# Score, value and state products in smaller TensorE tiles, 192 keys for each half of the queries

**Trace summary.** How to read it: one execution, slowest core, us unless ns; L and a number is a source line. 1 busy time by engine, 2 the same in 40 slices (tenths; PEclk the granted TensorE clock), 3 DMA queues, 4 the chain that set the end, 5 groups by cost and what they waited for, 6 DMA issues and landing times.

```text
span 2073.2 us, 44250 instructions
## 1 busy us (share of the span) xinstructions
PE 1951.6 (94%) x14464; PEld 1432.1 (69%) x14464; DVE 1599.4 (77%) x4864; ACT 1004.6 (48%) x2519; POOL 627.1 (30%) x896
## 2 busy tenths in 40 slices
PE   6999999999999999999999999999999999999996
PEld 4576765787667876577765777667776678766785
DVE  6976699577995679957799567996689866898664
ACT  2346344564355533555436454355543555535543
POOL 3432233222332223322233222432123322243220
PEclk9999999999999999999999999999999999999998
DMA  6010110010000100001000011000110001100010
GB/s 216 1 35 24 36 33 6 30 45 26 23 13 24 46 30 20 13 24 48 28 19 13 24 49 34 13 22 15 50 34 12 23 14 52 32 12 24 12 47 22
DMA packets 58756, 64.52 MB, mean 31 GB/s; under 512 B 15996, under 2 KB 41104, under 8 KB 58512
## 3 DMA queue, kind: packets, MB, share of 16 engines
q1 hardware_dynamic: 53904, 57.24, 8.4%
q10 hardware_dynamic: 4608, 4.20, 0.6%
HBM read 19.43 MB, written 4.19 MB: 11 GB/s over the span
## 4 chain that ended last, share of the span: by engine, by line
PE 43%; issue 26%; DVE 12%; POOL 8%; DMA 2%; SPq 1%; ACT 1%; POOLq 0%; DVEq 0%; ACTq 0%
PE psum L911 6%; PE psum L822 6%; PE psum L925 6%; PE psum L845 5%; PE psum L889 3%; PE psum L880 3%; PE psum L812 3%; PE psum L863 2%; DMA row<-X 2%; POOL zz L506 2%; PE psum L829 2%; POOL qT L511 1%; POOL rstd L414 1%; DVE big L964 1%; PE psum L917 1%
## 5 line engine op out<-in xcount | busy, mean ns | idle before, releaser
L414 POOL TENSOR_TENSOR rstd<-ve,mhalf 128x1 f32<-128x1 f32 x192 | 117.3, 611 | 695.6 <-DVE ve L956 375.9
L911 PE MATMUL psum<-hT,w 128*128 128x128 f32 x2560 | 324.8, 278 | 2.1 <-ACT hT L537 1.8
L911 PEld LDWEIGHTS psum<-hT,w 128*128 128x128 f32 x2560 | 304.4, 192 | 26.0 <-issue 20.9
L537 ACT ACTIVATE big<-big,gr 128x256 f32<-128x256 f32 (+1 forms) x512 | 294.1, 577 | 56.3 <-DVE gr L1144 56.0
L506 POOL TENSOR_TENSOR zz<-zz,mhalf 128x16 f32<-128x16 f32 x64 | 186.3, 2911 | 177.3 <-DVE zz L1098 177.3
L822 PE MATMUL psum<-wqkv,hT 128*128 128x512 f32 x512 | 232.5, 597 | 0.0
L1138 DVE CUSTOM_DVE_ANT_0 big<-psum,band 128x256 f32<-128x256 f32 (+1 forms) x512 | 187.1, 402 | 14.0 <-issue 13.3
L925 PE MATMUL psum<-w,big 128*128 128x256 f32 (+1 forms) x768 | 190.9, 391 | 0.8 <-DVE big L1197 0.8
L537 ACT ACTIVATE hT<-psum 128x256 f32<-128x256 f32 x128 | 49.2, 384 | 291.0 <-PE psum L803 127.3
L537 ACT ACTIVATE big<-psum 128x512 f32<-128x512 f32 (+2 forms) x192 | 136.0, 717 | 111.3 <-PE psum L822 108.6
L537 ACT ACTIVATE big<-psum,b1g 128x128 f32<-128x128 f32 (+1 forms) x384 | 111.8, 368 | 146.5 <-PE psum L911 93.8
(11 more groups left out here) (140 smaller groups left out, 3683.4 us busy)
## 6 DMA issues: line engine op xcount, KB each, us to landing
K<-K SPq DMA_DIRECT2D x64, 256.0 KB, 2.4
V<-V SPq DMA_DIRECT2D x64, 256.0 KB, 2.5
K<-x SPq DMA_DIRECT2D x32, 128.0 KB, 2.1
x<-x SPq DMA_DIRECT2D x32, 128.0 KB, 2.4
out<-V ACTq DMA_DIRECT2D x32, 128.0 KB, 1.7
hT<-X SPq DMA_DIRECT2D x64, 56.0 KB, 1.9
wqkv<-wqkv SPq DMA_DIRECT2D x2, 1536.0 KB
w<-w SPq DMA_DIRECT2D x2, 1364.0 KB
```

The costliest lines, as they stand in the source:

```text
L414: g.tensor_tensor(rstd[u][:, :], ve[u][:, :], mhalf[:, 0:1], ALU.pow).then_inc(*I(u, name))
L537: return nc.scalar.activation(out_, in_, func, **kw)
L911: ins = mm(S[:, c + n * P:c + (n + 1) * P], w1_s[l][:, k, o + j * P:o + (j + 1) * P], hT[u][:, k, 1:P + 1], start=k == 0, stop=k == KD - 1)
```

**Old kernel.**

| | before |
|---|---|
| time, median of 3 (lowest to highest) | 2076.86 us (2074.66 to 2077.59) |
| the profiled execution's own time, and its span | 2074.95 us, 2073.2 us |
| granted TensorE clock | 0.984 |
| PE busy, instructions | 1951.6 us (94%), 14464 |
| PEld busy | 1432.1 us (69%) |
| DVE busy | 1599.4 us (77%) |
| ACT busy | 1004.6 us (48%) |
| POOL busy | 627.1 us (30%) |
| chain that ended last, by engine | PE 43%, issue 26%, DVE 12%, POOL 8%, DMA 2% |

**Task.**

```
scores, attention of one layer (per sequence; HEADS 8, DIM_HEAD 64, WINDOW 128):
    q, k = l2norm(q) * qs, l2norm(k) * ksc;  q, k = rotary_xpos(q, k)
    sim = einsum('bhwid,bhwjd->bhwij', bq * 8.0, look_around(bk))   # keys: previous window and own one
    mask = (i < j) | (i > j + WINDOW) | (j == -1)
    attn = softmax(where(mask, -max, sim));  out = einsum('bhwij,bhwjd->bhwid', attn, bv)
    x = x + out @ wo;  h = layernorm(shift_token(x)) * lg + lb;  h = h @ w1 + b1
    a, g = split(h, 2);  x = x + (a * gelu(g)) @ w2 + b2
linear attention ahead of the layers (16 heads of 16):
    Wc = cumsum(W * R / Gc) * Gc        # W = K outer V, per head a 16 x 16 state
    O1 = einsum('blhd,blhde->blhe', Q, Wc);  E = V[1:] - O1[:-1]
    W2 = cumsum(K2 outer E);  O2 = einsum('blhd,blhde->blhe', Qm, W2)
    out = (O1 + O2) @ c_proj_w.T
whole: x = x + layernorm(linear_attention(layernorm(x)));  x = x + layernorm(two_layers(layernorm(x)))
```

**Change tried.** The scores of a head become four 64x64 tiles: each half of the queries meets 128 keys and then the 64 other keys that it can see, 192 in place of 256 columns; a small product is put ahead of each score stage. Mask, exponent and sums go over 192 columns; the mask has one form for first chunks and one for others, and is made on VectorE at the start. The probabilities of the 128 keys are transposed in two steps of four heads, the 64-key tails in a step `pt` of their own, by products with the identity in 64x64 tiles. The value products are taken for each half of the queries. The state product computes only 32x32 blocks; VectorE copies them out of PSUM, and GpSimd spreads them over the heads and adds them to the state. The copies of ScalarE, the buffers and the step names follow, and the turn order (`PERIOD`, `BEGIN`) of all engines is new.

```diff
 PREV = (0, 2)
-WINDOW = (slice(0, 2), slice(1, 3))
-OWN_HALF = (1, 0)
+SEEN = P + P // 2
 
 
...
-        def seen(u, l, first):
-
-            if first:
-                return slice(OWN, OWN + 1), slice(OWN_HALF[l], OWN_HALF[l] + 1)
-            return WINDOW[l], slice(0, 2)
+        QUERIES = (slice(0, HALF), slice(HALF, P))
+
+        def seen_by(l, half):
+
+            whole, part = (PREV[l], OWN) if half == 0 else (OWN, PREV[l])
+            return whole, (part, QUERIES[half])
+
+        def probabilities(u):
+            return big[u].rearrange("p (h n) -> p h n", h=AH)[:, :, 0:SEEN]
 
...
+            def grow_state(u, state, n):
+                pool.wait_ge(dve_done[u], at(dve_done, u, f"dS{n}"))
+                if n == 2:
+                    pool.wait_ge(pool_done[u], at(pool_done, u, "S1"))
+                spread = KTf[u].rearrange("p (t c a e) -> p t c a e", t=LT, c=LPT // 2, a=2)
+                for t in range(LT):
+                    ins = g.tensor_tensor(
+                        spread[:, t], dS[n - 1][u].rearrange("p (t a e) -> p t a e", t=LT, a=2)[
+                            :, t, None, :, :].to_broadcast([P, LPT // 2, 2, LD]),
+                        head1[:, :].rearrange("p (c a) -> p c a", a=2)[:, :, :, None].to_broadcast(
+                            [P, LPT // 2, 2, LD]), ALU.mult)
+                ins.then_inc(*I(u, f"E{n}"))
+                pool.wait_ge(pool_done[u], at(pool_done, u, f"E{n}"))
+                st = state[u][:, :, :].rearrange("p t n -> p (t n)")
+                g.tensor_tensor(st, st, KTf[u], ALU.add).then_inc(*I(u, f"S{n}"))
 
             def column(dst, src, n):
...
             def outer(u, k_tok):
 
                 for t in range(LT):
-                    ins = mm(psum[u][:, BANK + t * P:BANK + (t + 1) * P], k_tok[u][:, t * P:(t + 1) * P],
-                             values[u][:, t * LPT // 2:(t + 1) * LPT // 2, :, :], start=True, stop=True)
+                    for j in range(LPT // 2):
+                        ins = mm(psum[u][j * PAIR:(j + 1) * PAIR, BANK + t * PAIR:BANK + (t + 1) * PAIR],
+                                 k_tok[u][:, t * P + j * PAIR:t * P + (j + 1) * PAIR],
+                                 values[u][:, t * LPT // 2 + j, :, :], start=True, stop=True)
                 return ins
 
...
-                    slots, keys = seen(u, l, prog.first[u])
+
+                    def tile_scores(n, i, r, half, slot, keys, c0):
+                        rows, q = slice(r * AD, (r + 1) * AD), QUERIES[half]
+                        c0 += r * BANK + n * 2 * P
+                        return mm(S[q, c0:c0 + keys.stop - keys.start], qrT[u][rows, i, q],
+                                  K[u][rows, slot, i, keys], start=True, stop=True)
+
+                    mm(S[0:QUAD, 0:1], qrT[u][:, PAIRS[s][0], 0:QUAD], K[u][:, OWN, PAIRS[s][0], 0:1],
+                       start=True, stop=True)
                     for n, i in enumerate(PAIRS[s]):
-                        for r in range(2):
-                            rows = slice(r * AD, (r + 1) * AD)
-                            c0 = r * BANK + n * 2 * P
-                            ins = mm(S[:, c0 + P * keys.start:c0 + P * keys.stop], qrT[u][rows, i, :],
-                                     K[u][rows, slots, i, :], start=True, stop=True)
+                        for half in range(2):
+                            if not (prog.first[u] and half == 0):
+                                for r in range(2):
+                                    ins = tile_scores(n, i, r, half, seen_by(l, half)[0], slice(0, P), 0)
+                    for n, i in enumerate(PAIRS[s]):
+                        for half in range(2):
+                            if not (prog.first[u] and half == 1):
+                                for r in range(2):
+                                    ins = tile_scores(n, i, r, half, *seen_by(l, half)[1], P)
                     ins.then_inc(*I(u, f"{s}_{l}"))
                     yield
-                elif s in ("p0", "p1", "p2", "p3"):
+                elif s in ("p0", "p1"):
 
                     i = int(s[1])
-                    pe.wait_ge(act_done[u], at(act_done, u, f"e{i}_{l}"))
-                    if i < 2:
+                    pe.wait_ge(act_done[u], at(act_done, u, f"e{2 * i + 1}_{l}"))
+                    if i == 0:
                         pe.wait_ge(dve_done[u], at(dve_done, u, f"m3_{l}"))
-                    else:
-                        out_of_bank = act_done if i == 2 else dve_done
-                        pe.wait_ge(out_of_bank[u], at(out_of_bank, u, f"p{i - 2}_{l}"))
-                    keys = seen(u, l, prog.first[u])[1]
-                    for h in range(2):
-                        for n in range(keys.start, keys.stop):
-                            c0 = (i % 2) * BANK + (2 * h + n) * P
-                            p0 = 512 * i + (2 * h + n) * P
-                            ins = tr(S[:, c0:c0 + P], big[u][:, p0:p0 + P], ident[:, :])
+                    for h in range(AH // 2):
+                        ins = tr(S[:, i * BANK + h * P:i * BANK + (h + 1) * P],
+                                 probabilities(u)[:, i * AH // 2 + h, 0:P], ident[:, :])
                     ins.then_inc(*I(u, f"{s}_{l}"))
                     yield
+                elif s == "pt":
+
+                    pe.wait_ge(act_done[u], at(act_done, u, f"p0_{l}"))
+                    pe.wait_ge(dve_done[u], at(dve_done, u, f"p1_{l}"))
+                    for h in range(AH):
+                        for half, q in enumerate(QUERIES):
+                            c0 = half * BANK + h * HALF
+                            if h == half == 0:
+                                mm(S[q, 0:HALF], probabilities(u)[:, 0, P:SEEN], ident[:, q], start=True, stop=True)
+                                continue
+                            ins = mm(S[q, c0:c0 + HALF], probabilities(u)[q, h, P:SEEN], ident[q, q],
+                                     start=True, stop=True)
+                    ins.then_inc(*I(u, f"pt_{l}"))
+                    yield
                 elif s == "rdT":
-                    pe.wait_ge(dve_done[u], at(dve_done, u, f"p3_{l}"))
+                    pe.wait_ge(dve_done[u], at(dve_done, u, f"pt_{l}"))
                     pe.wait_ge(pool_done[u], at(pool_done, u, f"rdb_{l}"))
                     for t in range(AT):
                         ins = tr(S[:, BANK + t * P:BANK + (t + 1) * P], rdb[u][:, t * P:(t + 1) * P], ident[:, :])
                     ins.then_inc(*I(u, f"rdT_{l}"))
                     yield
                 elif s == "av":
-                    pe.wait_ge(act_done[u], at(act_done, u, f"p2_{l}"))
-                    slots, keys = seen(u, l, prog.first[u])
+                    pe.wait_ge(act_done[u], at(act_done, u, f"pt_{l}"))
+
+                    def values_by(h, half, slot, keys, p, start, stop):
+                        t, r = divmod(h, 2)
+                        c0 = half * BANK + t * HALF
+                        return mm(S[r * AD:(r + 1) * AD, c0:c0 + HALF], V[u][keys, slot, h * AD:(h + 1) * AD],
+                                  big[u][keys, 256 * h + p:256 * h + p + HALF], start=start, stop=stop,
+                                  skip_group_check=True)
+                    for half in range(2):
+                        if half == 1:
+                            pe.wait_ge(act_done[u], at(act_done, u, f"rdT_{l}"))
+                        if not (prog.first[u] and half == 0):
+                            for h in range(AH):
+                                ins = values_by(h, half, seen_by(l, half)[0], slice(0, P), half * HALF, h < 2,
+                                                prog.first[u])
                     for t in range(AT):
-                        for n in range(keys.start, keys.stop):
-                            for r in range(2):
-                                h = 2 * t + r
-                                ins = mm(S[r * AD:(r + 1) * AD, t * P:(t + 1) * P],
-                                         V[u][:, WINDOW[l].start + n, h * AD:(h + 1) * AD],
-                                         big[u][:, 256 * h + n * P:256 * h + (n + 1) * P],
-                                         start=n == keys.start, stop=n == keys.stop - 1)
+                        for half in range(2):
+                            if not (prog.first[u] and half == 1):
+                                for h in (2 * t, 2 * t + 1):
+                                    ins = values_by(h, half, *seen_by(l, half)[1], P, prog.first[u] and t == 0, True)
...
-            def grow_state(u, state, n):
-
-                ds = psum[u][:, BANK:BANK + D].rearrange("p (t h e) -> p t h e", t=LT, h=LPT)
-                v.tensor_tensor(tmp[u].rearrange("p (t h e) -> p t h e", t=LT, h=LPT), ds,
-                                head1[:, None, :, None].to_broadcast([P, LT, LPT, LD]),
-                                ALU.mult).then_inc(*I(u, f"dS{n}"))
```

(107 more changed lines are left out.)

11 lines of the change are left out of this document (6 added, 5 removed), and 12 rows, old and new, of tables (BEGIN, DVE_STEPS).

**Forecast.** TensorE was taken to bound the kernel (busy 1951.6 of 2073.2 us). Attention +25 and state products -10 gave +15 us; weight loads could add 50, waits might give 10 back; forecast 2090 us, range 2000 to 2150.

**Effect.** Run time went up by 2.1%.

| | before | after |
|---|---|---|
| time, median (lowest to highest) | 2076.81 us (2074.66 to 2077.59), 4 runs | 2119.51 us (2117.26 to 2120.62), 4 runs |
| ratio, 95% interval | | 1.0211 [1.0194, 1.0227] |
| span of the profiled execution | 2073.2 us | 2116.9 us |
| granted TensorE clock | 0.984 | 0.983 |
| PE busy, matmul instructions | 1951.6 us, 14464 | 1975.0 us, 21824 |

The change made the kernel 42.7 us slower. The mean granted clock is the same, so it doesn't explain this difference. TensorE is busy 23.4 us longer and not busy 20.3 us longer. From the page of the changed kernel: busy times, one of the two instruction queues, the chain that ended last by engine.

The account below looks back on a forecast made before the run.

Parts of the forecast that it names:

- 10 us off TensorE's waits: TensorE's waits for other engines: the new turn order may take 10 us off them.
- Attention, 36 ns for every small instruction and +25 us: Attention's 164 small instructions per full chunk of a layer, at 36 ns each: 0.44 us more, +25 us over 56.
- State products, -10 us: State products on TensorE: from 256 at 182 ns (46.6 us) to 1024 at 36 ns (36.9 us), -10 us.
- Load-bound value products, +50 us more: Halved value products, and score tiles likewise: bound by weight loads, 56 ns per 64 columns; could add 50 us more.
- The other side, 25 ns an instruction and 1990 us: Attention's tiles with 64 columns or fewer moving run near 25 ns, chunk 1.4 us less, kernel near 1990 us; faster: 0.39.

**Why the prediction was wrong.**

The prediction said slower, by 13 us (2090 us); measured was slower by 42.7 us (2119.51 against 2076.81 us), inside the stated range of 2000 to 2150 us. The side was right and the size was not.

**Main cause of the measured time.** The attention's smaller products, in the turn order that came with them. With scores, mask, exponent, transposes and value products put back as before, and all else of the change kept, the kernel took 2085.98 us instead of 2119.51: 33.5 of the 42.7 us. TensorE's busy time fell from 1975.0 to 1938.3 us with it. Part of this is how the products meet the loop of TensorE's program: with the loop's branch moved behind a long product the changed kernel took 2107.86 us, and with attention put back as well 2088.66, which leaves 19.2 us for the products themselves. The rest, some 14 us, needs both the short products and the branch placed just after them; at most 13 us of the 33.5 go with a lower granted clock (0.983 against 0.989, an estimate from the two clocks and spans).

**The step that failed: 10 us off TensorE's waits.** The prediction took the waits as a gain from the new turn order, with no row behind it. The time in which TensorE is not busy rose by 20.3 us instead (121.6 to 141.9), so this term alone is off by 30 us, as much as the whole forecast was. Runs one step apart divide it. With the state products alone in tiles, in the old turn order, it rose by 15.9 us, as TensorE had 24.7 us less to do and waited for its neighbours instead. The new turn order with the work on GpSimd added 7.6 us of it and 11.4 us of busy time, and the attention's products took 3.2 us off it.

Told by time, the new turn order cost 18.3 us: 2085.98 us with the old attention products and state tiles, against 2067.68 us with state tiles in the old order. The work handed to GpSimd isn't the reason by itself, as taking it back to VectorE in the new order made 2119.35 us; which of the new order's places costs it stays open.

**The loop's branch.** The prediction never looked at where it fell. The new turn order put it behind 32 short products. TensorE then issued nothing for 2.9 to 3.2 us in each of five passes (0.7 to 0.9 us before), and the second product of the feed-forward, w2, took 4.5 to 5.8 us behind it instead of 3.05. The granted clock was at its lower level, 1.2 GHz, for all or part of that product (0.50 to 0.68 on the mean), after TensorE had stood idle. Moving the branch by one turn gave 11.7 us back, though in the pass at 1022 us the lower clock then stood a few microseconds later, behind another wait. A stall at the branch is what one would expect by the Trainium skill, "Runtime: NRT & Kernel Launch", section "Instruction fetch mechanics", where a taken branch out of the fetched window waits for its target; the trace agrees that the stall stands at the branch, and three packets of the instruction queues move in the stretch from 1024 to 1028 us, around it, but no run separated the fetch from other costs of a branch.

**Attention, 36 ns for every small instruction and +25 us.** The price held on average: the 9600 tiled instructions of scores, tails and values took 326.7 us of TensorE in their groups, 34 ns each (44.6 ns for 64x64 tiles with 128 moving columns, 27.8 and 23.1 with 64, 38.0 for the tails, 36.6 for 128x64). The other 384, the full-height products at the head of each score stage and of the tails, show 112 and 164 ns in their groups, 49.6 us instead of 13.8. That isn't their own price as far as it was tried: a second small product in every score stage raised TensorE's busy time by 8.6 us, 34 ns an instruction, where its group showed 25.9 us. What the sum left out is the 8 first chunk-layers: they go from 40 to 108 instructions each, at the same prices 9 us more (an estimate), so that the prediction's own working gives +33 and not +25 us. Measured were 36.7 us of busy time, and 19.2 to 33.5 us of time. In the Trainium skill, "TensorEngine Tiling (Array Packing)", section "Restrictions and Gotchas", transpose mode of fp32 is said to be excluded by column tiling. No run tried a tiled transpose; in the trace the tails are products with the identity, two instructions each, 1920 for 960 tails, where a transpose of 128x128 is one.

**State products, -10 us.** By the rows they gave -26.7 us (1024 instructions at 19.4 ns, not 36). Alone in the kernel before they made it 7.8 us faster (2067.68 us), because 16 of the 25 us that TensorE gained came back as waits for VectorE and others. So the -10 us nearly came true in time, but by luck: the price was nearly double what was measured, and the waits that came back were left out.

**Load-bound value products, +50 us more.** The value products got cheaper, 120.8 to 114.6 us, and their weight loads kept the load path busy for 96.9 us (107.0 before), 25 ns a load where the prediction took 56. So loading 64 columns of weights for 64 moving ones didn't bind them. The 8 us by which the forecast of 2090 us went beyond its sum with the waits' 10 us off can only have come from this term, which no run bears out.

**The other side, 25 ns an instruction and 1990 us.** The 64x64 tiles with 64 moving columns did run at 23.1 and 27.8 ns, but the tails, of the same shape, at 38.0, the 128x64 ones with 64 at 36.6, and those with 128 moving at 44.6.

The account, from runs one step apart: state products in tiles -7.8 us, new turn order with GpSimd's part +18.3 us, attention's products +33.5 us (of which 14 us only with the branch behind the tails), in all 44.0 us over the 2075.5 us that the kernel before took beside these runs. With the 15 further tail products left out the kernel took 2092.86 us, 26.7 us less than the changed one, though TensorE was busy 58.7 us less. In the rows the transposes rose most of attention's parts, by 31.8 us (136.3 to 168.1); how the 33.5 us divide among scores, tails and values was not shown, as no run put one of them back alone. Nor did a run put the smaller products into the old turn order, so how much of their cost a better order would save stays open.

**What to carry to other kernels.**

Before cutting products into smaller tiles, count instructions, in the odd first passes too: an fp32 product is two, an fp32 transpose one, so saved columns can be lost to doubled instructions. Price a stage by the engine's whole busy time with and without it, as the busy times of groups overlap. On an engine that bounds, look at what stands just ahead of the loop's branch: behind 12 long products the stall was under 1 us here, behind 32 short ones 3 us. In a kernel with a written turn order a cheaper stage gives back only what the other engines' turns allow, so the gain of rows is an upper bound until the order is refitted.

**What the runs showed of the hardware.**

The restart behind TensorE's loop branch isn't a constant: 0.2 to 0.9 us with 12 long products ahead of it, 1.5 to 2.0 us with 8 transposes, 2.9 to 3.2 us with 32 short products, and 7.1 to 7.6 us with the same short products and 256 more matmul instructions in the kernel; with 15 of 16 tail products left out it was 6.1 to 7.0 us. Behind the stalls of 2.9 us and more the w2 product took 4.3 to 5.8 us where 3.05 us is usual, at a mean granted clock of 0.50 to 0.68; behind a stall of 1.45 us with the old attention products it ran at 1.00 (1006.5 to 1009 us of that trace). Products of 32x32 blocks with 128 rows, four side by side, took 19.4 ns of TensorE each instruction for 32 moving columns.
